# Turning x four rows ahead, completing GpSimd's first group before the second, and six banks for the last weights

## What was changed

`LEAD_X` goes from 6 to 4: x is transposed four rows ahead of the step, two steps later than before, and the loop begins at step -4. `turn_x` and `project` wait on other counts, since bank 5 is now used in another order. GpSimd runs `normalise(0, 0)` before `shift(0, 1)` and `scale_x(0, 1)`. The mean of group 1 leaves the turning of the weights and goes to steps -2 and -1; its square and variance go from steps -2 and -1 to 0 and 1, its high half from step 1 to 3. The last six blocks of weights are transposed into six PSUM banks instead of two, so that no transpose waits for the eviction of an earlier one of them.

```diff
--- before.py
+++ after.py
@@ -44,7 +44,7 @@
 R = 8
 PERIOD = 2 * R
 FIRST = 16
-LEAD_X = 6
+LEAD_X = 4
 V_ODD = 3
 V_EVEN = 2
 AFTER = 2
@@ -173,7 +173,8 @@
         ps_o = [pair[i][:, :].rearrange("p (a n) -> p a n", a=2)[:, :, 0:N] for i in range(2)]
         ps_vx, ps_g, ps_p = bank[4:6], bank[6], bank[7]
         ps_xt = bank[5].bitcast(F16)
-        ps_lg, ps_back, ps_w = bank[4], bank[5], bank[6:8]
+        ps_lg, ps_back = bank[4], bank[5]
+        ps_gn = bank[7]
 
 
         par_load = sem("par_load")
@@ -294,6 +295,11 @@
                 assert per * loop_start[0] + n > 0
                 eng.wait_ge(s, it * per + n)
 
+        def ps_w(w):
+
+            late = w - 2 * T * (T - 1)
+            return bank[late - 2] if late >= 2 else bank[6 + w % 2]
+
         def divide_std(eng, t, half):
 
             hs = slice(4 * half, 4 * half + 4)
@@ -501,9 +507,9 @@
 
             scale_x(0, 0)
             centre(0, 0)
+            normalise(0, 0)
             shift(0, 1)
             scale_x(0, 1)
-            normalise(0, 0)
             centre(0, 1)
             normalise(0, 1)
             residual(0, 0)
@@ -557,7 +563,7 @@
                     w = (2 * t + half) * T + k
                     act.wait_ge(wt_pe, w + 1)
                     act.activation(wth[:, k, 4 * half:4 * half + 4, t * P:(t + 1) * P],
-                                   ps_w[w % 2][:, :].rearrange("p (h q) -> p h q", h=4), ACT.Copy)\
+                                   ps_w(w)[:, :].rearrange("p (h q) -> p h q", h=4), ACT.Copy)\
                        .then_inc(wh_sb, 1)
 
             for t in range(T):
@@ -636,11 +642,11 @@
                     act.activation(vh[:, q // 4 % 2, u:u + 2, :].rearrange("p u n -> p (u n)"), ps_vx[i % 2][:, :],
                                    ACT.Copy).then_inc(vh_sb, 1)
 
-                m = ln_group(it, c, {1: -2, 2: 6}, 11)
+                m = ln_group(it, c, {1: 0, 2: 6}, 11)
                 if m:
                     wait(act, ln_centred, it, 2, m + 1)
                     square(m)
-                m = ln_group(it, c, {1: 1, 2: 9}, 7)
+                m = ln_group(it, c, {1: 3, 2: 9}, 7)
                 if m:
                     wait(act, ln_normed, it, 2, m + 1)
                     wait(act, x_pe, it, R, 4 * (m - 1))
@@ -736,13 +742,13 @@
                 link(dve.scalar_tensor_tensor(gn[:, 2, :], gn[:, 2, :], float(XB), gn[:, 3, :], ALU.mult, ALU.add))
                 dve.wait_ge(gn_mm, 1)
                 for e in range(2):
-                    dve.tensor_copy(gn_mean[:, :].rearrange("p (g e) -> p g e", e=2)[:, :, e], ps_w[1][:, 0:GRP])
-                link(dve.tensor_tensor(gn[:, 3, :], gn[:, 0, :], ps_w[1][:, 0:GRP], op=ALU.subtract))
+                    dve.tensor_copy(gn_mean[:, :].rearrange("p (g e) -> p g e", e=2)[:, :, e], ps_gn[:, 0:GRP])
+                link(dve.tensor_tensor(gn[:, 3, :], gn[:, 0, :], ps_gn[:, 0:GRP], op=ALU.subtract))
                 link(dve.tensor_tensor(gn[:, 3, :], gn[:, 3, :], gn[:, 3, :], op=ALU.mult))
                 dve.scalar_tensor_tensor(gn[:, 2, :], gn[:, 2, :], 1.0 / (cnt * XB), gn[:, 3, :],
                                          ALU.mult, ALU.add).then_inc(gn_part, 1)
                 dve.wait_ge(gn_mm, 2)
-                dve.tensor_scalar(gn[:, 4, :], ps_w[1][:, GRP:2 * GRP], EPS, None, ALU.add).then_inc(gn_var, 1)
+                dve.tensor_scalar(gn[:, 4, :], ps_gn[:, GRP:2 * GRP], EPS, None, ALU.add).then_inc(gn_var, 1)
                 dve.wait_ge(gn_std, 1)
                 link(dve.reciprocal(gn[:, 3, :], gn[:, 5, :]))
                 for e in range(2):
@@ -793,7 +799,7 @@
                 t, half, k = w // (2 * T), w // T % 2, w % T
                 dve.wait_ge(wh_sb, w + 1)
                 at = (slice(None), k, slice(4 * half, 4 * half + 4), slice(t * P, (t + 1) * P))
-                dve.tensor_tensor(wtl[at], ps_w[w % 2][:, :].rearrange("p (h q) -> p h q", h=4), wth[at],
+                dve.tensor_tensor(wtl[at], ps_w(w)[:, :].rearrange("p (h q) -> p h q", h=4), wth[at],
                                   op=ALU.subtract).then_inc(wl_sb, 1)
 
             for t in range(T):
@@ -877,15 +883,8 @@
             biased(T - 1, 1)
             normalised(T - 1, 0)
             normalised(T - 1, 1)
-            for n, w in enumerate(range(2 * T * (T - 1), 2 * T * T)):
+            for w in range(2 * T * (T - 1), 2 * T * T):
                 weights_lo(w)
-                if n == 1:
-                    dve.wait_ge(ln_scaled, 2)
-                    mean_of(1, 0)
-                if n == 3:
-                    mean_of(1, 1)
-                    dve.wait_ge(ln_summed, 4)
-                    mean_out()
 
 
             def step(it, c):
@@ -907,20 +906,20 @@
                     wait(dve, g_sb, it, 2 * PERIOD, 2 * c + 2)
                     dve.scalar_tensor_tensor(ps_o[c % 2], ps_o[c % 2], 1.0 / W_SCALE, gate[:, c % 2, :, :],
                                              ALU.mult, ALU.mult).then_inc(gated_sb, 1)
-                m = ln_group(it, c, {1: None, 2: 3}, 14)
+                m = ln_group(it, c, {1: -2, 2: 3}, 14)
                 if m:
                     wait(dve, ln_scaled, it, 2, m + 1)
                     mean_of(m, 0)
-                m = ln_group(it, c, {1: None, 2: 4}, 13)
+                m = ln_group(it, c, {1: -1, 2: 4}, 13)
                 if m:
                     mean_of(m, 1)
                     wait(dve, ln_summed, it, 4, 2 * m + 2)
                     mean_out()
-                m = ln_group(it, c, {1: -2, 2: 6}, 11)
+                m = ln_group(it, c, {1: 0, 2: 6}, 11)
                 if m:
                     wait(dve, ln_squared, it, 2, m + 1)
                     variance_of(0)
-                m = ln_group(it, c, {1: -1, 2: 7}, 10)
+                m = ln_group(it, c, {1: 1, 2: 7}, 10)
                 if m:
                     variance_of(1)
                     wait(dve, ln_ssummed, it, 4, 2 * m + 2)
@@ -967,10 +966,10 @@
                 for k in range(T):
                     w = (2 * t + half) * T + k
                     if w >= 2:
-                        pe.wait_ge(wl_sb, w - 1)
+                        pe.wait_ge(wl_sb, min(w - 1, 2 * T * (T - 1)))
                     for j in range(4):
                         blk = lg[:, t, 4 * half + j, :].rearrange("p (k t) -> p t k", t=T)[:, k, :]
-                        last = nc.tensor.transpose(ps_w[w % 2][:, j * P:(j + 1) * P], blk, ident[:, :])
+                        last = nc.tensor.transpose(ps_w(w)[:, j * P:(j + 1) * P], blk, ident[:, :])
                     last.then_inc(wt_pe, 1)
 
             for t in range(T):
@@ -1007,7 +1006,7 @@
                             pe.wait_ge(wl_sb, 2 * T * (T - 1))
                             for part, src in enumerate((1, 2)):
                                 pe.wait_ge(gn_part, part + 1)
-                                mm(ps_w[1][:, part * GRP:(part + 1) * GRP], mean_m[:, :], gn[:, src, :], start=True, stop=True)\
+                                mm(ps_gn[:, part * GRP:(part + 1) * GRP], mean_m[:, :], gn[:, src, :], start=True, stop=True)\
                                     .then_inc(gn_mm, 1)
 
                 passes(pe, t, logits)
@@ -1054,9 +1053,8 @@
                     last.then_inc(g_pe, 1)
 
                 def project(q, i):
-                    if i < 2:
-                        known = not isinstance(it, int) or R * it + q + i < S // 2
-                        wait(pe, xt_sb, it, R, q + i + known)
+                    if i == 0:
+                        wait(pe, xt_sb, it, R, q + 1)
                     if i != 1:
                         wait(pe, vl_sb, it, 24, 3 * q + i // 2)
                     for half in range(2):
@@ -1072,9 +1070,7 @@
                     m = q // 4
                     if q % 4 == 0:
                         wait(pe, xlo_done, it, 2, m + 1)
-                    if q == 1:
-                        pe.wait_ge(xt_sb, 1)
-                    wait(pe, vl_sb, it, 24, 3 * (q - 1) - 1)
+                    wait(pe, vl_sb, it, 24, 3 * q - 1)
                     for u in range(2 * T):
                         last = nc.tensor.transpose(ps_xt[:, u * P:(u + 1) * P],
                                                    xs[:, m % 2, 2 * (q % 4) + u // T, u % T, :], ident_h[:, :])
```

## The program it belongs to

```python
def reference(x, z, mask, gamma_m, beta_m, gamma_z, beta_z, w_z, b_z, w_v, b_v, w_g, b_g, w_o, b_o):
    # x (1,512,384,64), z (1,384,384,128); H = 8 heads of C = 32, all float32
    m = _gn(x)                                   # group norm, 32 groups of 2 channels
    zn = layer_norm(z, gamma_z, beta_z)
    logits = einsum('bqkz,zh->bhqk', zn, w_z) + b_z
    logits = logits + (INF * (mask - 1.0))
    w = softmax(logits, axis=-1)                 # 8 x 384 x 384
    mn = layer_norm(m, gamma_m, beta_m)
    v = (mn @ w_v + b_v).reshape(B, S, N, H, C)
    o = einsum('bhqk,bskhc->bsqhc', w, v)
    g = sigmoid(mn @ w_g + b_g).reshape(B, S, N, H, C)
    return x + (o * g).reshape(B, S, N, H * C) @ w_o + b_o
```

## Baseline

| | before |
|---|---|
| median of 3 runs | 3033.42 us (3032.96 to 3037.88) |
| profiled execution | 3032.52 us, span 3030.7 us |
| PE busy | 2878.2 us, 95% |
| DVE busy | 2244.3 us, 74% |
| ACT busy | 1947.1 us, 64% |
| POOL busy | 1735.2 us, 57% |
| chain that ended last | PE 85%, DVE 9%, issue 3%, POOL 2% |

### Its profile

The page is one execution under the profiler, slowest core; times in us unless marked ns, Lnnn a source line. Parts: engine busy times, 40 slices in busy tenths (PEclk is TensorE's granted clock), DMA queues, the critical chain, the costliest instruction groups (busy, mean ns, idle before and its releaser), DMA issues.

```text
span 3030.7 us, 158267 instructions
## 1 busy us (share of the span) xinstructions
PE 2878.2 (95%) x70202; PEld 2077.4 (69%) x70202; DVE 2244.3 (74%) x3533; ACT 1947.1 (64%) x3192; POOL 1735.2 (57%) x624
## 2 busy tenths in 40 slices
PE   6877759999999999999999999999999999999999
PEld 4555437777777777777777777777777777777776
DVE  7999976777777777777677777777777777777775
ACT  4665556666666666666666666666666666666665
POOL 4767666655555556555555665555556555555650
PEclk9998879999999999999999999999999999999999
DMA  8987711112222211222221112222211222221111
GB/s 348 392 329 324 303 43 55 51 60 66 66 66 66 63 58 45 66 66 66 66 66 55 53 58 66 66 66 66 66 55 45 66 66 66 66 66 55 49 58 39
DMA packets 213570, 286.79 MB, mean 95 GB/s; under 512 B 5366, under 2 KB 202104, under 8 KB 202248
## 3 DMA queue, kind: packets, MB, share of 16 engines
q1 hardware_dynamic: 211776, 276.84, 26.9%
q0 software_dynamic: 192, 0.59, 0.1%
q10 hardware_dynamic: 1032, 0.21, 0.0%
HBM read 227.29 MB, written 50.33 MB: 92 GB/s over the span
## 4 chain that ended last, share of the span: by engine, by line
PE 85%; DVE 9%; issue 3%; POOL 2%; ACT 0%; ACTq 0%; DVEq 0%; DMA 0%; POOLq 0%
PE pair L1036 50%; PE pair L1067 11%; PE pair L1052 11%; DVE reg_o L808 4%; PE pair L1091 4%; PE pair L1093 3%; PE pair L1092 3%; PE pair L1079 3%; DVE reg_a L825 3%; DVE reg_g L773 1%; POOL ln_rstd L488 0%; POOL reg_x L490 0%; POOL reg_g L306 0%; POOL reg_o L442 0%; PE pair L973 0%
## 5 line engine op out<-in xcount | busy, mean ns | idle before, releaser
L1036 PE MATMUL pair<-wth,reg_v 128*32 128x384 f16 x24576 | 1687.8, 327 | 4.5 <-issue 4.4
L628 ACT ACTIVATE reg_g<-pair,wback 128x384 f32<-128x384 f32 x1024 | 593.4, 580 | 835.6 <-PE pair L1052 835.3
L1036 PE MATMUL pair<-reg_w,reg_v 128*32 128x384 f16 x12288 | 1052.0, 326 | 1.7 <-issue 1.6
L897 DVE TENSOR_TENSOR reg_v<-pair,reg_v 128x512 f16<-128x512 f32 x768 | 530.5, 691 | 539.0 <-ACT reg_v L636 535.8
L1036 PEld LDWEIGHTS pair<-wth,reg_v 128*32 128x32 f16 x24576 | 675.5, 97 | 317.2 <-issue 9.3
L932 DVE TENSOR_TENSOR reg_g<-pair,reg_g 128x768 f16<-128x768 f32 x512 | 488.8, 955 | 126.4 <-ACT reg_g L660 121.5
L483 POOL TENSOR_TENSOR reg_x<-reg_x,ln_mean 128x1536 f32<-128x1536 f32 x64 | 176.8, 2762 | 670.5 <-DVE ln_mean L852 670.5
L908 DVE SCALAR_TENSOR_TENSOR pair<-pair,reg_g 128x768 f32<-128x768 f32 x512 | 494.9, 967 | 82.8 <-PE pair L1036 74.0
L636 ACT ACTIVATE reg_v<-pair 128x512 f16<-128x512 f32 x768 | 453.4, 590 | 1.1 <-PE pair L1067 1.1
L660 ACT ACTIVATE reg_g<-pair 128x768 f16<-128x768 f32 x512 | 415.2, 811 | 53.7 <-DVE pair L908 51.5
L1036 PEld LDWEIGHTS pair<-reg_w,reg_v 128*32 128x32 f16 x12288 | 341.5, 97 | 117.0 <-issue 3.2
(11 more groups left out here) (136 smaller groups left out, 4132.3 us busy)
## 6 DMA issues: line engine op xcount, KB each, us to landing
reg_v<-in_x SPq DMA_DIRECT2D x12, 4096.0 KB, 13.1
reg_x<-in_x SPq DMA_DIRECT2D x64, 768.0 KB, 5.2
reg_o<-in_x SPq DMA_DIRECT2D x64, 768.0 KB, 4.8
out<-reg_o SPq DMA_DIRECT2D x64, 768.0 KB, 7.1
reg_x<-in_L_conv_z SPq DMA_DIRECT2D x36, 1024.0 KB, 11.9
reg_z<-in_L_conv_z SPq DMA_DIRECT2D x36, 1024.0 KB, 12.4
mk<-in_L_conv_mask POOLq DMA_DIRECT2D x3, 192.0 KB, 2.9
reg_w<-in_L_conv_w_v ACTq DMA_DIRECT2D x1, 64.0 KB
```

The lines of the kernel that those rows point to most:

```text
L628: act.activation(gate[:, s % 2, a, :], ps_g[:, 0:N], ACT.Sigmoid, scale=wback[:, 1:2]).then_inc(g_sb, 1)
L897: dve.tensor_tensor(vl[at].rearrange("p u n -> p (u n)"), ps_vx[i % 2][:, :], vh[at].rearrange("p u n -> p (u n)"), op=ALU.subtract).then_ ...
L1036: last = mm(ps_o[c % 2][32 * j:32 * j + 32, a, :], v[:, b, T * s + k, h * HC:(h + 1) * HC], w[:, k, h, :], start=k == 0 and n == 0, stop=k ...
```

## Forecast, written ahead of the run

TensorE bounds the loop, so its entry decides: 6.8 us earlier start against 7.6 lost by step 5, 0.4 for x and 1.4 for slow matmuls, about 2.6 us slower. Predicted 3036 us, 8 in 10 between 3031 and 3042.

## Measured

The kernel needs nearly the same time, 0.15% more.

| | before | after |
|---|---|---|
| median of 20 runs | 3034.07 us (3029.60 to 3040.63) | 3037.88 us (3034.18 to 3044.72) |
| profiled execution | 3032.52 us, span 3030.7 us | 3042.70 us, span 3040.9 us |
| PE busy | 2878.2 us | 2884.0 us |
| chain that ended last | PE 85%, DVE 9%, issue 3% | PE 84%, DVE 9%, issue 4% |

The ratio after to before is 1.0015, 95% interval 1.0009 to 1.0021: some 4.6 us slower (0.0015 x 3034); the medians lie 3.8 us apart. The two profiled executions lie 10.2 us apart, more than the medians; the one of after is the third longest of its own 20 runs. So places in the traces are compared, and not spans.

What follows compares the result with a forecast made beforehand.

Steps and rivals of the forecast that it cites:

- earlier start of the loop: At the loop's entry: step 1 starts about 6.8 us earlier than in the kernel before.
- waits and slow matmuls in its first steps: Steps 1 to 5 lose 7.6 us, late copy of x adds 0.4, matmuls at lower clock some 1.4.
- a stall of 2.14 us in step 1: TensorE's stall in step 1, with slow matmuls behind it, disappears; set against some 10 us of new holding.
- the mechanism: VectorE no longer held beside GpSimd's second-group shift and scale; first group's rows and last weights about 6.3 us earlier.
- The six banks: Last weights at the loop's entry: with the later turn perhaps 1 us saved, hidden behind the second group.
- The price: Second group's later work delays GpSimd's third group; VectorE, then TensorE at row 3's output, held some 10 us.
- the third group's mean: Still asked for by VectorE in step 3, behind GpSimd's 13.5 us of residual, shift and scale; holds VectorE some 10 us.
- the late copy of x: Waiting for x, now copied later, adds 0.4 us.
- The slow matmuls: TensorE's matmuls at a lower clock behind the long stall add some 1.4 us.
- slower loop: In the loop itself no loss was expected, since the copy of x ends about 0.9 us ahead of its reader.

Runs made afterwards that it cites:

- a repair that had won 12.6 us at step 6: Changed kernel with GpSimd's first residual ahead of the second group's power and the third group taken up two steps later: 3031.78 us, ratio to before 0.9998.

## Afterwards

### Why the prediction was right, and where a step of it missed

What was forecast: about 6.8 us of an earlier start of the loop, paid by 9.4 us of waits and slow matmuls in its first steps, together 2.6 us slower, inside 0.2%. What was measured: a ratio of 1.0015 (1.0009 to 1.0021), about 4.6 us slower, inside the range.

**The main cause.** The loop starts some 6 us earlier and is 5 us behind at step 6, a net loss of about 11 us, because VectorE is held in order behind GpSimd's queue. At step 2 the kernel after is even 9.0 us ahead, since a stall of 2.14 us in step 1, with slow matmuls behind it, is gone as forecast; steps 3 to 6 then lose 14.1 us. VectorE waits 10.00 us for the first residual and 4.75 us for the third group's scale, and TensorE, busy for all 20 us from 440 to 460 us in the kernel before, is busy for 12.02 us in the kernel after. With the residual made earlier, the third group taken up two steps later and the store ahead of a wait of SyncE, the same kernel took 3026.28 us, ratio 0.9976 (0.9967 to 0.9985) to the kernel before. So without these holds the change is a gain of about 7 us. The three repairs were not tried on the kernel before, so it is not shown whether they would gain something there too.

**The earlier start: the mechanism was right.** The forecast was that VectorE is held only while GpSimd's shift and scale run. With GpSimd's old order put back alone, two masked maxima of VectorE took 3.66 and 3.76 us instead of 0.56, step 6 ended 5.4 us later, and the ratio to the kernel before rose from 1.0015 to 1.0038. In the kernel before, GpSimd even stood 3.79 us for VectorE's variance, so its own queue did not delay the first group. The trace shows which operations are held. The maximum reads two tensors from SBUF and was held to the end of GpSimd's operation; a sum over one tensor of SBUF took 0.94 us beside GpSimd's low half, as alone (0.95). GpSimd paid as well: 4.93 us for a shift that took 3.45 when moved away from VectorE's work. The Trainium skill, page "SBUF — State Buffer", section "SBUF: two separate sides", says that VectorE and GpSimd share one pair of ports, which goes as a lock for a whole instruction to whichever starts first: a GpSimd operation, or a VectorE operation in a two-port mode or, where GpSimd's operation reads SBUF, with two SBUF inputs. By that rule each maximum has to wait for the end of the running GpSimd operation, and the trace agrees: the two long ones ended 0.4 us behind the ends of shift and scale.

**The six banks: missed.** The forecast put them, with the later turn, at 1 us, and hidden behind the second group. With two banks put back alone, step 6 ended 2.5 us later (step 20 1.7 us). The ratio was 1.0022 (1.0012 to 1.0031) against 1.0015, which alone would not part the two. GpSimd's scale of the second group ended at nearly the same time in both, at 413.93 us with two banks and 414.06 with six, but that is not what the mean waited for last: its second half waited for VectorE's work of step -1, behind the turned weights, and began at 419.12 us instead of 416.38. An operation in an in-order queue has as many conditions as it has forerunners.

**The size of the earlier start: near, but by luck.** Step 0 came 6.0 us earlier, where the forecast had step 1 some 6.8 us earlier. Yet with GpSimd's old order alone the turn of x in step 0 came 6.6 us later, and with two banks alone 2.7 us later. If these add up, some 3 us were lost again before the end of step 0, a cost that the forecast did not have. The first turn of x in the kernel came 8.0 us earlier (407.27 us instead of 415.24), and 2.0 of them had gone by the turn in step 0. No run puts back the later turn of x, or the second group's later mean, alone, so the cause of this loss stays open. It hid what the six banks were worth.

**The price: right in kind, too small in size.** The forecast followed only one of the two holds, the third group's mean. It did not see that VectorE's first final sum, in step 2, needs a residual that GpSimd makes behind the second group's low half; that wait of 10.00 us was the longest of the stretch. The total suffered little, because both waits are for operations that lie behind one another in the same queue of GpSimd, and the scale ends last: from step 1 to step 5 the kernel before took 24.1 us and the kernel after 33.2, where 31.7 with 0.4 beside were forecast. With the residual alone made earlier, step 6 ended 4.5 us earlier. For waits on the late copy of x 0.4 us had been forecast; in step 1 alone TensorE waited 0.78 us for it.

**The slow matmuls: a little too small.** 1.4 us were forecast. From step 5 to step 7 the kernel before took 10.1 us and the kernel after 12.1, with no wait between: 2.0 us. Further slow matmuls lie in step 3, and their time is part of the 33.2 us. In the stretch from 440 to 460 us the mean granted clock is 0.76 against 1.00; groups of matmuls that start 0.16 us apart at full clock start 0.32 us apart behind the stall. These are the two levels, 2.4 and 1.2 GHz. TensorE had stood 4.65 us before the clock first fell, and it fell again during a wait of 3.33 us:

```profile
446.70 0.29 PE L1065 MATMUL pair<-wvg_hi,reg_a 128*32 128x256 f16 x4 [4.65 <-DVE reg_v L896]
...
447.31 0.54 PE L1035 MATMUL pair<-wth,reg_v 128*32 128x384 f16 x4
447.63 0.54 PE L1035 MATMUL pair<-reg_w,reg_v 128*32 128x384 f16 x4
...
454.74 0.23 PE L1087 MATMUL pair<-wo_hi,reg_g 128*128 128x64 f16 x1 [3.33 <-DVE reg_g L931]
```

**The sum.** 6.0 us won; 9.0 us lost from step 1 to step 5 and 2.0 us behind it: 5.0 us, against 4.6 us by the ratio. The runs show no slower loop from there on. From the turn in step 20 to the last output the kernel before took 2488.9 us in its one trace, and six kernels that turn x four rows ahead took 2488.4 to 2493.7, 2491.6 on average, depending on small issue gaps that fall at other places each time. In the six comparisons the ratio and the place of step 20 agree within about 1 us, but the interval of each ratio reaches 2 to 4 us to either side. With all three repairs the kernel was 7.4 us ahead at step 20 and 7.3 us by its ratio (4.5 to 10 us by the interval), so a loop that is 5 us slower is excluded; one that is slower by 1 or 2 us stays open.

### What to carry to other kernels

When a group of work is moved later, write down for every in-order queue, the DMA queue's own among them, which later operation stands behind it and at which step it is asked for: here a gain of 6 us became a loss of 5 by two operations that nobody had moved, and of a repair that had won 12.6 us at step 6, 7 us were gone again at step 20 through a third queue. Two engines can block each other without any semaphore: an operation that takes 3.66 us in one place and 0.55 in another is a sign to look at what the other engine runs at that time. And judge such a change by the start of a late step in both traces, beside the ratio of many runs, and not by two spans, when these scatter by more than the effect.

### What the runs showed of the hardware that had not been expected

Even a tiny operation is held: VectorE's scaling of 4 numbers per partition, 0.17 us elsewhere, took 1.95 us beside GpSimd's multiply, and ended with it. The reciprocal of such 4 numbers just ahead of it, beside the same multiply, took 0.18 us and was not held, so size does not decide it:

```profile
399.33 3.04 POOL L496 TENSOR_TENSOR reg_x<-reg_x,ln_rstd 128x1536 f32<-128x1536 f32 x1
...
400.23 0.18 DVE L791 RECIPROCAL einv<-esum 128x4 f32<-128x4 f32 x1 [0.48 <-ACT reg_g L558]
400.44 1.95 DVE L792 TENSOR_SCALAR einv<-einv 128x4 f32<-128x4 f32 x1
```

GpSimd's power on 24 numbers per partition took 5.63 us beside a VectorE operation with two SBUF inputs (1.76 us from 393.47 us on) and 4.17 us later, in the second group. These rows are of the kernel after.
